# Attention stage: row maxima stored in three transfers inside a later pair's loads, split after two masks, with heads scaled after four

### Which function is being tuned?

```python
def _L0_attn_ref(x, Wq1, Wq2, Wk1, Wk2, Wv, Wo, lq1, lk1, lq2, lk2):
    ...
    s1 = jnp.einsum('bhqd,bhkd->bhqk', q1, k1) * scale
    s2 = jnp.einsum('bhqd,bhkd->bhqk', q2, k2) * scale
    a1 = jax.nn.softmax(jnp.where(causal, s1, neg_inf), axis=-1)
    a2 = jax.nn.softmax(jnp.where(causal, s2, neg_inf), axis=-1)
    lam = jnp.exp(jnp.sum(lq1 * lk1, axis=-1)) - jnp.exp(jnp.sum(lq2 * lk2, axis=-1)) + LAM_INIT
    comb = a1 - lam[None, :, None, None] * a2
    out = jnp.einsum('bhqk,bhkv->bhqv', comb, v)
    mu = jnp.mean(out, axis=-1, keepdims=True)
    var = jnp.mean(jnp.square(out - mu), axis=-1, keepdims=True)
    normed = (out - mu) * jax.lax.rsqrt(var + LN_EPS)
    ...
```

### Which lines change?

It has five parts. (1) The operand tile holds queries and keys apart, so that the rows of maxima of both heads lie side by side: three transfers in place of six, each issued as soon as its part is split. (2) These three transfers come after the first 12 loads of pair t+3, and the other 13 loads after them. (3) The transposed row of maxima is negated by ScalarE behind the exponential of step 28, in place of VectorE, and has a semaphore of its own. (4) GpSimd splits the maxima ahead of its third mask in place of its fourth, and scales the heads ahead of its fifth in place of its third. (5) TensorE waits for the loads of a pair at its first item of maxima in place of the top of the step loop.

```diff
--- before.py
+++ after.py
@@ -623,7 +623,8 @@
                51, 51, 53, 54, 55, 55, 58, 59, 60, 61, 62, 63, 66, 66, 67, 67, 68]
     PV_AT = [9, 16, 21, 24, 30, 34, 36, 37, 40, 43, 50, 53]
     COPY_AT = [37, 54]
-    SCALE_AT, PARTS_AT = 2, 3
+    ROWS_AT = RING_AT[2] + 1
+    SCALE_AT, PARTS_AT = 4, 2
 
     def ring_step(t, k):
 
@@ -639,6 +640,9 @@
         for k in range(len(RING)):
             if ring_step(t, k):
                 RING_NO.setdefault(ring_step(t, k), len(RING_NO))
+    IN_RING, READ_NO = list(RING_NO), {}
+    for step in IN_RING:
+        READ_NO[step] = step[1] if step[0] == "rows" else len(READ_NO) - sum(one[0] == "rows" for one in IN_RING[:len(READ_NO)])
 
     with ExitStack() as ctx:
         m, last = Mem(nc, ctx, "att"), Mem(nc, keep, "att")
@@ -658,15 +662,15 @@
         stp = [m.ps(f"st{i}") for i in range(NS)]
         op = m.ps("pv")
         loaded, max_placed, o_stored = m.sems("loaded", SL), m.sems("max_placed", SL), m.sems("o_stored", 2)
-        (ones_set, ring_ready, ring_read, max_joined, mp_steps, mp_ready, st_ready, exp_done, masked, pv_done, o_copied,
+        (ones_set, ring_ready, ring_read, rows_read, max_joined, mp_ready, st_ready, exp_done, masked, pv_done, o_copied,
          norm_steps, joined, summed, scaled, head_ready) = (m.sem(n) for n in (
-             "ones_set", "ring_ready", "ring_read", "max_joined", "mp_steps", "mp_ready", "st_ready", "exp_done", "masked",
+             "ones_set", "ring_ready", "ring_read", "rows_read", "max_joined", "mp_ready", "st_ready", "exp_done", "masked",
              "pv_done", "o_copied", "norm_steps", "joined", "summed", "scaled", "head_ready"))
         pd = parts.rearrange("k m (t a d) n -> t k d a m n", d=D, a=2)
         vd = values.rearrange("(t a) p n -> t p a n", a=2)
         hd = heads.rearrange("(b c) p (s h n) -> b h p c s n", c=GB, s=GT, h=H // 2)
         LOADS = 16 * (2 * len(PARTS6) * 2 + 1)
-        PLACED = 16 * 6
+        PLACED = 16 * 3
 
         def store(sp, t):
             q = t % 2
@@ -682,16 +686,15 @@
         def load(sp, t, s, piece=0, pieces=1):
             wanted = [(n, part, mat) for n, (a, b) in enumerate(PARTS6) for side, part in ((0, a), (2, b)) for mat in range(side, side + 2)]
             for n, part, mat in wanted[piece * len(wanted) // pieces:(piece + 1) * len(wanted) // pieces]:
-                sp.dma_start(ops[s][n * D:(n + 1) * D, :, mat, :], pd[t, part, :, :, mat]).then_inc(loaded[s], 16)
+                sp.dma_start(ops[s][n * D:(n + 1) * D, mat // 2, mat % 2::2, :], pd[t, part, :, :, mat]).then_inc(loaded[s], 16)
             if piece == pieces - 1:
                 sp.dma_start(va[s].rearrange("p a t v -> p a (t v)"), vd[t]).then_inc(loaded[s], 16)
 
         def sync(sp):
             def place(t, s):
-                sp.wait_ge(mp_ready, t + 1)
-                for k in range(3):
-                    for a in range(2):
-                        sp.dma_start(ops[s][KR + k:KR + k + 1, a, 0:2, :], mpart[a * NM // 2:(a + 1) * NM // 2, k, :]).then_inc(max_placed[s], 16)
+                for k, steps in enumerate((1, 3, 4)):
+                    sp.wait_ge(mp_ready, 4 * t + steps)
+                    sp.dma_start(ops[s][KR + k:KR + k + 1, 0], mpart[:, k, :]).then_inc(max_placed[s], 16)
 
             later = later_weights(I, C)
             for t in range(1, 3):
@@ -704,11 +707,13 @@
                 if t + 3 < T:
                     if t:
                         sp.wait_ge(pv_done, t * NGR)
-                    load(sp, t + 3, (t + 3) % SL)
+                    load(sp, t + 3, (t + 3) % SL, 0, 2)
                 if t == 0:
                     sp.wait_ge(ones_set, 2)
                 if t + 1 < T:
                     place(t + 1, (t + 1) % SL)
+                if t + 3 < T:
+                    load(sp, t + 3, (t + 3) % SL, 1, 2)
                 if t < SL:
                     for dst, src, sem in later[t::SL]:
                         sp.dma_start(dst, src).then_inc(sem, 16)
@@ -731,15 +736,21 @@
                 copies = ((0, 3), (1, VC)) if row else ((0, P - VC),)
                 return [(0, P - VC, bass.AP(keys.tensor, keys.offset, (keys.ap[0], *copies))), (P - VC, P, keys[:, row:row + VC])]
 
+            def bank_free(k):
+                if k >= NB:
+                    was = IN_RING[k - NB]
+                    pe.wait_ge(rows_read if was[0] == "rows" else ring_read, READ_NO[was] + 1)
+
             def max_item(t, n):
                 a, item = ITEMS[n]
                 k, s = RING_NO["max", t, n], t % SL
-                if k >= NB:
-                    pe.wait_ge(ring_read, k - NB + 1)
+                bank_free(k)
+                if n == 0:
+                    pe.wait_ge(loaded[s], LOADS * (t // SL + 1))
                 one = ring[k % NB]
                 for x, (mp, i, c) in enumerate(item):
                     w, diag = min(GN, (i + 1) * P - c * GN), i // HB == c
-                    of, keys = ops[s][0:KR, a, mp, i * P:(i + 1) * P], ops[s][0:KR, a, 2 + mp, c * GN:c * GN + w]
+                    of, keys = ops[s][0:KR, 0, 2 * a + mp, i * P:(i + 1) * P], ops[s][0:KR, 1, 2 * a + mp, c * GN:c * GN + w]
                     if not diag:
                         ins = in_tiles(one[:, 0:w], of, keys)
                         continue
@@ -773,8 +784,8 @@
                 (half, j, off), (a, mp), s = GROUPS[n // 4], BLOCKS[n % 4], t % SL
                 if t * NST + n >= NS:
                     pe.wait_ge(exp_done, t * NST + n - NS + 1)
-                in_tiles(stp[(t * NST + n) % NS][:, off:GN], ops[s][:, a, 2 + mp, j * P:(j + 1) * P],
-                         ops[s][:, a, mp, half * GN + off:(half + 1) * GN]).then_inc(st_ready, 1)
+                in_tiles(stp[(t * NST + n) % NS][:, off:GN], ops[s][:, 1, 2 * a + mp, j * P:(j + 1) * P],
+                         ops[s][:, 0, 2 * a + mp, half * GN + off:(half + 1) * GN]).then_inc(st_ready, 1)
 
             def pv(t, g):
                 half, j, off = GROUPS[g]
@@ -789,15 +800,12 @@
                                            start=(j == 0), stop=(j == HB * (half + 1) - 1), tile_position=(0, row))
                 ins.then_inc(pv_done, 1)
 
-            pe.wait_ge(loaded[0], LOADS)
             for n in range(NI):
                 max_item(0, n)
             max_rows(0)
             for t in range(-1, T + 1):
                 if 0 <= t < T:
                     pe.wait_ge(max_placed[t % SL], PLACED * (t // SL + 1))
-                if t + 2 < T:
-                    pe.wait_ge(loaded[(t + 2) % SL], LOADS * ((t + 2) // SL + 1))
                 for n in range(NST):
                     if 0 <= t < T:
                         scores(t, n)
@@ -815,14 +823,23 @@
                                     max_rows(pair)
                                 else:
                                     turn_sums(pair, x)
-            pe.wait_ge(ring_read, len(RING_NO))
+            pe.wait_ge(ring_read, len(RING_NO) - T)
 
         def scalar(act):
             def copy_o(t, x):
                 act.wait_ge(pv_done, t * NGR + SUMS[x])
                 if t:
-                    act.wait_ge(ring_read, RING_NO["turn", t - 1, x] + 1)
+                    act.wait_ge(ring_read, READ_NO["turn", t - 1, x] + 1)
                 act.activation(ot[:, x], op[:], ACT.Copy).then_inc(o_copied, 1)
+
+            def max_row(t):
+                k = RING_NO["rows", t, 0]
+                act.wait_ge(ring_ready, k + 1)
+                if t:
+                    act.wait_ge(mp_ready, 4 * t)
+                act.activation(mneg[:, 0], ring[k % NB][0:NM, 0:P], ACT.Copy, scale=-1.0).then_inc(rows_read, 1)
+
+            max_row(0)
 
             for t in range(T + 1):
                 for n in range(NST):
@@ -833,6 +850,8 @@
                             act.wait_ge(pv_done, t * NGR + g - R + 1)
                         act.wait_ge(st_ready, t * NST + n + 1)
                         act.activation(pr[:, g % R, b, off:GN], stp[(t * NST + n) % NS][:, off:GN], ACT.Exp, scale=SCALE).then_inc(exp_done, 1)
+                    if n == ROWS_AT and t + 1 < T:
+                        max_row(t + 1)
                     for x in range(2):
                         late, at_ = divmod(COPY_AT[x], NST)
                         if n == at_ and 0 <= t - late < T:
@@ -840,23 +859,23 @@
 
         def gpsimd(pool, between):
             done = Chain(pool, summed)
-            steps, mc = Chain(pool, scaled), Chain(pool, mp_steps, 3)
+            steps, mc = Chain(pool, scaled), Chain(pool, mp_ready, 4)
 
             def max_parts(t):
 
                 mc.turn(t)
-                pool.wait_ge(ring_read, RING_NO["rows", t, 0] + 1)
+                pool.wait_ge(rows_read, t + 1)
                 if t:
                     pool.wait_ge(max_placed[(t - 1) % SL], PLACED * ((t - 1) // SL + 1))
                 mc.link(pool.tensor_copy(mpart[:, 0], mneg[:, 0]))
                 mc.link(pool.tensor_tensor(mneg[:, 1], mneg[:, 0], mpart[:, 0], ALU.subtract))
```

(24 more changed lines are left out.)

### What does the profiler show before the change?

One profiled execution on the slowest core, in us unless ns is written; L12 is line 12 of the kernel. 1 busy time (PEld: TensorE's weight loads), 2 busy tenths in 40 slices (PEclk: granted clock), 3 DMA queues, 4 the chain that ended last, 5 costly groups with the idle time before them and its releaser, 6 DMA issues.

```text
span 3329.4 us, 114068 instructions
## 1 busy us (share of the span) xinstructions
PE 3164.6 (95%) x45502; PEld 2159.1 (65%) x45502; DVE 2674.2 (80%) x6084; ACT 2311.2 (69%) x4989; POOL 1774.0 (53%) x3181
## 2 busy tenths in 40 slices
PE   8999899999999999999999998999989989969987
PEld 6776455555555555555555554888878876648863
DVE  7887899999999999999999992566675658856657
ACT  5665587788888878888878876777666666635533
POOL 1341377777777777777777777111111115646752
PEclk9999899999999999999999999999999999989989
DMA  7788433333333333333333322222216225346658
GB/s 235 236 281 264 92 85 82 82 86 89 80 83 85 87 83 87 80 83 85 87 83 86 80 61 68 90 91 77 70 55 183 77 69 160 118 139 192 196 179 317
DMA packets 381497, 396.59 MB, mean 119 GB/s; under 512 B 121704, under 2 KB 294760, under 8 KB 378920
## 3 DMA queue, kind: packets, MB, share of 16 engines
q1 hardware_dynamic: 366088, 349.32, 38.1%
q0 software_dynamic: 13728, 37.83, 3.1%
q10 hardware_dynamic: 1152, 2.14, 0.2%
HBM read 230.29 MB, written 157.25 MB: 116 GB/s over the span
## 4 chain that ended last, share of the span: by engine, by line
PE 67%; POOL 9%; SPq 6%; DVE 6%; DMA 5%; ACT 3%; issue 3%; POOLq 0%; ACTq 0%; DVEq 0%
PE att_st L720 12%; PE att_pv L788 9%; PE att_ring L748 5%; SPq L694 5%; PE att_ring L720 4%; PE prj_qk L572 4%; PE ffn_ya L1136 3%; PE ffn_hp L1155 3%; PE ffn_ya L1587 3%; PE ffn_hp L2247 3%; PE ffn_yo L1166 3%; POOL att_orms L881 2%; DMA att_ops_more<-att_mpart 2%; POOL att_p L907 2%; PE ffn_yo L1618 2%
## 5 line engine op out<-in xcount | busy, mean ns | idle before, releaser
L835 ACT ACTIVATE att_p<-att_st 128x512 f32<-128x512 f32 (+3 forms) x3072 | 1309.4, 493 | 366.9 <-PE att_st L720 352.1
L921 DVE TENSOR_REDUCE att_mcol<-att_ring 128x1 f32<-128x512 f32 (+1 forms) x2048 | 1225.4, 649 | 88.9 <-PE att_ring L720 43.9
L720 PE MATMUL att_st<-att_ops_more 99*32 99x512 bf16 (+3 forms) x9216 | 703.0, 326 | 17.8 <-DMA att_ops_more<-att_mpart 15.8
L907 POOL TENSOR_SCALAR_AFFINE_SELECT att_p<-att_p 128x512 f32<-128x512 f32 x512 | 325.7, 637 | 326.1 <-ACT att_p L835 313.8
L788 PE MATMUL att_pv<-att_p,att_va_more 128*32 128x512 f32 (+3 forms) x4608 | 484.9, 488 | 4.3 <-POOL att_p L907 3.1
L720 PEld LDWEIGHTS att_st<-att_ops_more 99*32 99x32 bf16 x9216 | 272.0, 96 | 289.1 <-ACT att_p L835 94.5
L748 PE MATMUL att_ring<-att_ops_more 96*32 96x256 bf16 (+5 forms) x6912 | 385.2, 285 | 0.1
L720 PE MATMUL att_ring<-att_ops_more 96*32 96x512 bf16 x3072 | 319.5, 383 | 1.3 <-DMA att_va_more<-values 1.3
L753 PE MATMUL att_ring<-c_mask,c_identb 128*32 128x32 bf16 (+2 forms) x5632 | 301.3, 187 | 0.0
L720 PE MATMUL att_st<-att_ops 99*32 99x512 bf16 (+3 forms) x3072 | 239.6, 328 | 12.5 <-DMA att_ops<-att_mpart 12.4
L1001 POOL TENSOR_TENSOR ffn_rstd<-ffn_var,c_neghalf 128x4 f32<-128x4 f32 x48 | 48.4, 1008 | 357.1 <-DVE ffn_var L1266 357.0
(11 more groups left out here) (352 smaller groups left out, 7147.1 us busy)
## 6 DMA issues: line engine op xcount, KB each, us to landing
att_ops_more<-parts SPq DMA_DIRECT2D x1152, 64.0 KB, 3.0
parts<-prj_pt SPq DMA_DIRECT2D x128, 384.0 KB, 4.0
att_ops<-parts SPq DMA_DIRECT2D x384, 64.0 KB, 3.0
moe_work<-moe_rows SPq DMA_DIRECT2D x79, 261.0 KB
values<-prj_vs SPq DMA_DIRECT2D x16, 1024.0 KB, 6.5
heads<-att_ofin SPq DMA_DIRECT2D x128, 128.0 KB, 2.5
ffn_os<-heads SPq DMA_DIRECT2D x16, 1024.0 KB, 4.9
c_xw<-moe_outs SPq DMA_DIRECT2D x16, 1024.0 KB, 9.8
```

Source lines behind the costliest of these rows:

```text
L720: ins = nc.tensor.matmul(out[row:row + VC], stationary[:, row:row + VC], moving, start=start, stop=stop, tile_position=(0, row))
L835: act.activation(pr[:, g % R, b, off:GN], stp[(t * NST + n) % NS][:, off:GN], ACT.Exp, scale=SCALE).then_inc(exp_done, 1)
L907: pool.affine_select(out=d, in_=d, compare_op=ALU.is_ge, fill=0.0, base=0, pattern=[[0, 4], [1, P]], channel_multiplier=-1).then_inc(maske ...
L921: ins = v.tensor_reduce(to[:, h, c, i % HB if c else i:(i % HB if c else i) + 1], of[:, 0:w], AX.X, ALU.max)
```

### How long did it take before?

| | |
|---|---|
| time, median of 3 | 3335.95 us (3332.91 to 3337.68) |
| the profiled execution | 3331.1 us, span 3329.4 us, granted TensorE clock 0.978 |
| busy over the span | PE 3164.6 us (95%), PEld 2159.1 (65%), DVE 2674.2 (80%), ACT 2311.2 (69%), POOL 1774.0 (53%) |
| busy between 1000 and 1400 us (attention) | PE 394.59, PEld 231.29, DVE 375.41, ACT 323.66, POOL 300.91, clock 1.00 |

### What was expected?

TensorE was taken to set the pace: 0.95 less 0.59, 0.36 us a pair, times 62 is 22 us longer, less 3 us at the start and a little for absorbed waits: 16 us longer, 3352 us, between 3300 and 3370.

### Did it help?

New time over old: 1.0082, so slower.

The changed kernel took 3362.95 us (median of 6 runs, 3360.61 to 3370.52) beside 3336.81 us for the kernel before (6 runs): a ratio of 1.0082, 95% interval 1.0065 to 1.0099. It is slower, by 26 us between the medians and by 27 us by the ratio.

What follows compares the result with a forecast made beforehand.

Steps and rivals of the forecast that it cites:

- The new wait: TensorE's product of group 8 waits for GpSimd's mask five, ending near 1045.2: 0.9 to 1.0 us a pair, taken as 0.95.
- The old wait: TensorE's weight loads idle atop each pair until the maxima's transfers land: 0.59 us a pair, removal worth 37 us at most.
- The start of the first pair: At the first pair, three transfer issues fewer were to save about 3 us.
- Waits that the new one would absorb: TensorE's waits on ScalarE, absorbed by the wait at group 8's product, were to make the loss a little less.
- the exchange of the negation between VectorE and ScalarE: VectorE and ScalarE exchange about 0.3 us a pair, which neither is short of.
- The rival by which the time would have fallen: TensorE's short waits on ScalarE and VectorE swallow most of the added wait: about 3305 us; faster by over 0.2%, chance 0.30.

### Why was the prediction right?

**The main cause.** The change removes TensorE's wait for the maxima at the top of the pairs (it fell on three pairs in four) and puts a longer one in the middle of every pair. It takes two parts of the change together, the new order of GpSimd's work and the later negation on ScalarE. Once the negation is done, GpSimd takes its work in order: split, masks three and four, scaling of the heads, mask five. The product of group 8 needs mask five, and from the start of the transpose of the row of maxima to that product TensorE now takes 8.69 us in place of 7.67 us. The rest of the pair fell from 18.64 to 18.11 us. The difference, 0.49 us in 62 pairs, is 30 us, and the measured kernel is 27 us slower, a ratio of 1.0082. With GpSimd's order alone put back the kernel took 0.9948 of the time before (0.9933 to 0.9963), and with the negation alone put back on VectorE 0.9963 (0.9944 to 0.9982): either of the two put back turns the loss into a gain.

**The new wait.** It was forecast from GpSimd's durations in the kernel before: from 1.5 us of split, 1.3 us of two masks, 3.5 us of scaling and 0.65 us of a mask, 7.0 us behind a start that ScalarE's negation sets. The changed kernel's GpSimd took from 1023.56 to some 1030.6 us, 7.0 us. The forecast for the product was 0.9 to 1.0 us later; it came 1.02 us later. The profile shows 0.60 us of that as idle time of the matmuls right before the product, and names the exponentials (`ACT att_p`) as releaser. The mask writes the same tile and ends last: the last exponential that the product needs was done near 1028.5 us, the mask near 1030.6, and the product started at 1030.76. With the negation moved ahead of one exponential the profile names GpSimd's mask for the same wait.

**The old wait.** It was priced at the idle time of the weight loads, 0.59 us a pair. With the new transfers and layout alone, and both the order and the negation as before, a pair took 25.76 us in place of 26.31 us, 0.55 us less, and the profile showed no idle time of the matmuls at all between 1000 and 1400 us. The idle time of the matmuls, 0.34 us a pair (15.1 us in 44 pairs), would have been too low. The maxima land 5 us ahead of use, as forecast. The price is a mean: 14 of 52 pairs of the kernel before took 25.6 to 25.8 us already, no longer than a pair without the wait.

**The start of the first pair.** This small term was wrong. Three transfers in place of six were to save 3 us. The queue was busy with them for 1.91 us in place of 3.81 us, so their issue saved 1.9 us at most; but the last of them landed only 5.8 us after its issue where the last of six had landed 2.7 us after its own, and the first scores started at 363.1 in place of 361.2 us. Counted from the first transpose of a row of maxima, the first scores started 17.5 to 19.0 us later in the five kernels with three transfers, and 16.3 and 17.4 us later in the two with six, so three were at no advantage. What delays that landing stays open.

**Waits that the new one would absorb.** The 3 us set aside for them did not appear: the rest of the pair took 18.08 to 18.14 us in every kernel that was freed of the old wait, whether the product of group 8 waited or not. This, the start and the two waits explain why the forecast of 16 us was too small. In the two profiled executions, 31 us apart, 15 us are missing from it: 8 us for the waits (0.49 us a pair in place of 0.36), 5 us for the start, which lost 1.9 us and did not save 3, and these 3 us. Over all runs the difference is 27 us, and 11 us are missing. All errors had the same sign, so none hid another; but the direction hung on the difference of two close terms, 0.95 and 0.59 us.

**What the prediction took too lightly.** It called the exchange of the negation between VectorE and ScalarE one that neither engine is short of. That holds for their busy time, and not for the moment. On ScalarE the negation stood behind the exponential of step 28 and began 1.18 us behind the start of the transpose. With the negation on VectorE GpSimd could begin its split 0.75 us behind it, with the negation on ScalarE 1.49 us. The prediction had the later start in its sum, and so its size, but did not see that this exchange decides between gain and loss. With the negation alone put back on VectorE the kernel took 0.9963 of the time before (0.9944 to 0.9982), and with GpSimd's order alone changed in the kernel before it took 0.9958 (0.9939 to 0.9977). So neither part loses by itself. The order alone uses up the 0.8 us that mask five had to spare in the kernel before (1044.29 less 1043.5) and makes the stretch from transpose to product 0.35 us longer (8.02 us), less than the old wait that it also removes. The late negation adds another 0.67 us to it (8.69 us), and with that the sum is a loss. Moving the negation ahead of one exponential won back 0.46 us a pair and nearly all of the loss (1.0004, 0.9988 to 1.0020). The negation on ScalarE has a second price, hidden as long as mask five is late: with the old order on GpSimd, TensorE still waited for ScalarE to give a ring bank back, and that stretch took 7.88 us in place of 7.68 us with VectorE negating.

**The rival by which the time would have fallen.** It was that TensorE's short waits behind the new one swallow it. They didn't: a delay of 1.02 us at the product of group 8 stayed in the length of the pair in full. TensorE had no slack to give: without either wait, in the kernel with the new transfers and layout alone, the profile has it busy for 400.00 of 400 us, with modelled ends of the matmuls.

**Which instructions show a wait, and what fewer transfers saved.** The Trainium skill, in "TensorE: Matmul & The Clock Gate", section "Architectural detail: the array is 16× 32×32, not 1× 128×128", says that TensorE can pull weight loads ahead of matmuls in flight, while ScalarE and VectorE take their queues strictly in order, as does each core of GpSimd. By that rule the weight loads run dry before the matmuls do, and a wait shows longer on them; the traces agree, with 0.77 us on the weight loads and 0.60 us on the matmuls at the same product. They also show GpSimd in program order: mask five began at 1029.97, right behind the scaling, though ScalarE had started that group's last exponential at 1027.92 and such a one takes 0.6 us. The Trainium skill, in "DMA: Bandwidth & Descriptors", section "Anatomy of one DMA — SWDGE (gpsimd) path", puts a nearly constant 2.0 us on setup and completion of a transfer, for another path of issue; here transfers of 8 KB landed in a median of 1.9 us and those of 4 KB in 1.7 to 1.8 us, so that fewer and larger ones saved time of issue and none of landing.

### What carries over to other kernels?

When work is moved within an in-order engine, walk that engine's queue forward from the moment when its input is ready, with the durations of the trace, up to each result that the pacing engine needs, and compare each end with the moment of its use in the old trace; here that gave the new wait of 1.02 us to within 0.12 us. An engine with busy time to spare can still be the wrong place for a small operation: what counts is when its queue comes to it, here 0.7 us for an operation of 0.25 us. And a bundle of changes may hold a gain that one part of it spends: the new transfers and layout alone were worth 1.2% (ratio 0.9881, 0.9858 to 0.9904), and the whole lost 0.8%.

### What was not expected of the hardware?

ScalarE's negation of a 32x128 row out of PSUM took 251 ns and VectorE's 269 ns, so the engines are nearly equal for it, and the place in the queue is what differed. The three or six small transfers of the first pair landed 2.7 to 5.8 us after issue, where such transfers took a median of 1.8 to 1.9 us over the whole run; they stood among the loads of other pairs, and whether that is the reason was not shown.
